# Second depthwise convolution of the first four images in two pairs, and the first pair's output products placed ahead of the third block's keys

## The chip, the cores and the metric

One Trainium2 chip. The batch of 128 images is split over 8 cores, 16 images each. Every core runs the same program on its own images with all parameters, and no core talks to another. The metric is device time in microseconds (us) of the slowest core. Engines are named as in the profile: PE (TensorE) with its weight loads PEld, DVE (VectorE), ACT (ScalarE), POOL (GpSimd), SP (the queue that issues all DMAs).

## The reference, cut to what matters

Input x is (128, 512, 14, 14) in fp32. With 4 heads of 128 channels:

```python
out = batchnorm(x)
qkv = einsum(w_qkv_pw, depthwise3x3(out, w_qkv_dw))      # 512 -> 3 x 512
q, k, v = split(qkv); k = bilinear_to_7(k); v = bilinear_to_7(v)
attn = softmax((q @ k^T + bias) * SCALE)                  # 196 x 49 per head
o = attn @ v
o = einsum(w_out_pw, depthwise3x3(o, w_out_dw)) + x       # residue
return einsum(w_mlp, relu(batchnorm(o))) + o
```

Each image so passes through a first depthwise convolution, an attention, a second depthwise convolution, an output product and an MLP product.

## The kernel before, in words

**Layout.** Channels lie on the 128 partitions in T = 4 channel tiles t. Images are worked in blocks. The first convolution and the keys use `BLOCKS` (L39): two blocks of two images (0 and 1), then three of four (2, 3, 4). "The third block" is block 2, images 4 to 7; "the fourth block" is block 3, images 8 to 11. Softmax and attention go by pairs p = 0 to 7. The second convolution uses `BLOCKS2` (L42): the 16 images as three groups of four and then a last group cut into an upper and a lower half of its rows. Output product and MLP product go by units u = 0 to 7, a pair of images each (the last two units are row halves).

**Depthwise convolutions.** For every channel tile ACT writes the first tap into PSUM (`first_tap1` L634, `first_tap2` L641), DVE adds eight taps with `scalar_tensor_tensor` (`conv`, L839), the eighth into `y_stage`. `conv(c, n, u)` is one half, that is two channel tiles interleaved tap by tap, 16 instructions. The order of halves is `CONV_ORDER` (L48); PSUM space and staging space are handed from each half to the one behind it in this list, so `first_tap` of a half waits for the half before it. In the first convolution of four-image blocks two channel tiles share `x_pad`, so `norm` (L602, batch norm of x into the padded tile) of tiles 2 and 3 waits for the half with tiles 0 and 1. Two channel tiles of block 0 are convolved on PE with diagonal weights (`conv_product`, L378).

**Attention.** `take_y` (ACT, L658) copies y, `bilinear` (POOL, L938 to L949) makes the 7x7 maps `yb`; PE makes keys (`keys`, L391), brings them back through the query weights (`back`, L421), scores (`scores`, L437) and values (`values`, L408). DVE adds the bias (L857), takes the row maximum (L861); POOL subtracts it (L960), ACT takes the exponential (`exp`, L697), DVE sums (`total`, L865) and inverts (`invert`, L872), POOL multiplies (`normalise`, L969), PE transposes (`turn`, L455), ACT copies (`take_pt`, L702), PE multiplies with the values (`attend`, L466), and ACT writes the result into the padded tensor `o_pad` (`take_pv`, L715), which the second convolution reads.

**Behind the second convolution.** `high2` (ACT, L655) and `low2` (POOL, L955) split y_stage in a high and a low part; `out_product` (PE, L490) makes three fp32r products for each of four input tiles; `take_out` (ACT, L727), `residual` (POOL, L974), `relu` (ACT, L732), `highh` (ACT, L741), `lowh` (POOL, L979), then `mlp` (PE, L503), `take_mlp` (L746) and `add_mlp` (POOL L984, in the last two units DVE L878), and `store`. The weights of values, output and MLP arrive as twelve raw chunks (`load_raw`, L564) that ACT and POOL split (`high_weights` L752, `low_weights` L990).

**What sets the order.** Each engine and SP has one list of steps written out by hand, and runs it in that order; a step that waits holds everything behind it on its engine. PE products alternate between two PSUM banks, and each waits until the product two places ahead of it was copied out. `busy` (L356) is a product without use, there to keep PE going.

## Time and profile before

| | |
|---|---|
| two runs shown | 343.49 and 355.05 us, median 349.27 |
| profiled execution | 342.24 us; span of its slowest core 340.4 us |
| spans of the 8 cores | 335.5 to 340.4 us |
| mean granted TensorE clock by core | 0.960 to 0.970 |
| busy: PE, DVE, POOL, ACT | 90%, 80%, 67%, 57% of the span |
| chain that ended last: PE, DVE, ACT | 65%, 14%, 7% |
| DMA | 25.14 MB, mean 74 GB/s |

The profiled execution took 342.24 us of which 340.4 us are the span from the first to the last instruction of the slowest core, so 1.84 us lie around it. The median of the two runs stands 7.0 us above the profiled execution, the lower run 1.25 us above it. A busy share is an average over stages; the chain of waits says which engine ended last in each.

### The profile page before, as it was taken

To read this page: it belongs to the slowest core of one execution; us is meant where nothing else is said; L and a number is where in the kernel's file an instruction comes from. 1 tells how busy PE (TensorE), PEld (TensorE's weight loads), DVE (VectorE), ACT (ScalarE), POOL (GpSimd) and SP (SyncE) were. 2 spreads that over 40 slices of the span, in tenths; PEclk is the share of its full clock that TensorE was granted. 3 is DMA by queue.
4 is the path that set the end of the run, shared out by engine and by line. 5 is a ranking of instruction groups with operands and counts; after the bars stand their busy time and mean duration, and the time that the engine had idled before them with its cause. 6 is when DMAs were issued, how large, how long until landed. Compare 5 with 4: busy or idle time off the path is not lost.

```text
span 340.4 us, 4859 instructions; the slowest of 8 cores (335.5 to 340.4 us)
## 1 busy us (share of the span) xinstructions
PE 306.9 (90%) x1686; PEld 274.6 (81%) x1686; DVE 273.6 (80%) x354; ACT 193.8 (57%) x345; POOL 228.4 (67%) x218
## 2 busy tenths in 40 slices
PE   5997988644999998899999999999999999999976
PEld 2547978423879887789899988989989899999966
DVE  4979879999799998999999999898753499970101
ACT  4275454834682459576665587666153687755230
POOL 6465664687382847987648889877077479898350
PEclk9997999955799999999999999999999999999979
DMA  7988021221004401000160800003005121421702
GB/s 169 214 251 160 7 81 62 78 78 31 0 2 120 165 0 50 1 0 26 45 193 8 248 5 2 2 0 118 3 0 151 51 60 41 127 70 26 204 20 84
DMA packets 17464, 25.14 MB, mean 74 GB/s; under 512 B 5694, under 2 KB 14112, under 8 KB 17184
## 3 DMA queue, kind: packets, MB, share of 16 engines
q1 hardware_dynamic: 17440, 24.82, 26.1%
q8 instruction: 14, 0.23, 0.3%
q14 instruction: 10, 0.08, 0.1%
HBM read 18.40 MB, written 6.42 MB: 73 GB/s over the span
## 4 chain that ended last, share of the span: by engine, by line
PE 65%; DVE 14%; ACT 7%; issue 5%; POOL 4%; DMA 3%; POOLq 0%; SPq 0%; ACTq 0%; DVEq 0%
PE mm_ps L486 33%; PE att_ps L450 11%; DVE conv_ps L839 10%; PE mm_ps L402 7%; PE mm_ps L433 7%; PE mm_ps L417 4%; DMA res<-w_v 2%; POOL y_stage L938 2%; PE att_ps L474 2%; DVE y_stage L839 2%; POOL y_stage L941 1%; ACT conv_ps L638 1%; ACT z_sb L622 1%; ACT y_sb L666 1%; DMA par<-params 1%
## 5 line engine op out<-in xcount | busy, mean ns | idle before, releaser
L839 DVE SCALAR_TENSOR_TENSOR conv_ps<-o_pad,par,conv_ps 128x784 f32<-128x784 f32 (+1 forms) x140 | 110.3, 870 | 11.7 <-ACT conv_ps L646 11.2
L839 DVE SCALAR_TENSOR_TENSOR conv_ps<-x_pad,par,conv_ps 128x784 f32<-128x784 f32 x84 | 80.5, 1026 | 2.0 <-ACT conv_ps L638 2.0
L486 PE MATMUL mm_ps<-h_hi,wm_hi 128*128 128x392 f32 x128 | 45.7, 357 | 2.6 <-POOL h_lo L979 2.0
L486 PE MATMUL mm_ps<-o_hi,wo_hi 128*128 128x392 f32 x128 | 45.2, 353 | 2.5 <-ACT z_sb L746 1.4
L450 PE MATMUL att_ps<-a_sb,y_sb 128*98 128x196 f32 x256 | 44.3, 329 | 1.3 <-ACT a_sb L691 1.3
L486 PE MATMUL mm_ps<-h_hi,wm_lo 128*128 128x392 f32 x128 | 44.1, 345 | 0.0
L486 PE MATMUL mm_ps<-h_lo,wm_hi 128*128 128x392 f32 x128 | 44.1, 345 | 0.0
L486 PE MATMUL mm_ps<-o_lo,wo_hi 128*128 128x392 f32 x128 | 43.7, 341 | 0.0
L486 PE MATMUL mm_ps<-o_hi,wo_lo 128*128 128x392 f32 x128 | 43.6, 341 | 0.0
L450 PEld LDWEIGHTS att_ps<-a_sb,y_sb 128*98 128x98 f32 x256 | 41.8, 165 | 2.1 <-ACT a_sb L691 1.6
L955 POOL TENSOR_TENSOR o_lo<-y_stage,o_hi 128x784 fp32r<-128x784 f32 (+1 forms) x20 | 28.2, 1424 | 19.7 <-ACT o_hi L655 19.7
L979 POOL TENSOR_TENSOR h_lo<-z_sb,h_hi 128x392 fp32r<-128x392 f32 x32 | 32.5, 1028 | 11.6 <-ACT h_hi L741 11.5
L974 POOL TENSOR_TENSOR res<-z_sb,res 128x392 f32<-128x392 f32 x32 | 32.6, 1027 | 7.2 <-ACT z_sb L727 3.8
L938 POOL TENSOR_TENSOR y_stage<-y_stage,par 128x784 f32<-128x784 f32 (+1 forms) x18 | 26.4, 1466 | 13.5 <-DVE y_stage L839 9.3
L402 PE MATMUL mm_ps<-yb,wk 128*128 128x196 f32 (+1 forms) x160 | 29.5, 349 | 2.8 <-POOL yb L949 2.8
L402 PEld LDWEIGHTS mm_ps<-yb,wk 128*128 128x128 f32 x160 | 28.0, 222 | 4.5 <-POOL yb L949 3.8
L433 PE MATMUL mm_ps<-k_sb,wq 128*128 128x196 f32 (+1 forms) x160 | 27.2, 314 | 2.9 <-issue 1.9
L732 ACT ACTIVATE z_sb<-res,bn_shift,bn_scale 128x392 f32<-128x392 f32 x32 | 22.4, 710 | 11.9 <-POOL res L974 11.8
L960 POOL TENSOR_TENSOR s_sb<-s_sb,row_max 98x784 f32<-98x784 f32 x8 | 12.2, 1521 | 24.7 <-DVE row_max L861 24.7
L486 PEld LDWEIGHTS mm_ps<-h_hi,wm_hi 128*128 128x128 f32 x128 | 24.5, 191 | 5.0 <-POOL h_lo L979 3.0
L433 PEld LDWEIGHTS mm_ps<-k_sb,wq 128*128 128x128 f32 x160 | 22.8, 190 | 6.7 <-issue 4.5
L878 DVE TENSOR_TENSOR res<-mm_ps,res 128x392 f32<-128x392 f32 x8 | 4.5, 567 | 29.2 <-PE mm_ps L486 29.2
(83 smaller groups left out, 620.5 us busy)
## 6 DMA issues: line engine op xcount, KB each, us to landing
res<-x SPq DMA_DIRECT2D x32, 196.0 KB, 3.2
out<-res SPq DMA_DIRECT2D x32, 196.0 KB, 2.0
x_in<-x SPq DMA_DIRECT2D x12, 392.0 KB, 4.7
x_in<-x SPq DMA_DIRECT2D x8, 196.0 KB, 5.2
wk<-w_k SPq DMA_DIRECT2D x1, 1024.0 KB, 8.3
res<-w_v SPq DMA_DIRECT2D x4, 256.0 KB, 6.7
wq<-w_q SPq DMA_DIRECT2D x1, 1024.0 KB, 12.3
res<-w_out SPq DMA_DIRECT2D x4, 256.0 KB, 5.7
```

Source lines behind the costliest of these rows:

```text
L402: last = nc.tensor.matmul(to[:, h * images * J:(h + 1) * images * J], wk[:, s, heads * k + h, :], yb[:, s, img % G:img % G + images, 0:J], ...
L417: last = nc.tensor.matmul(to[0:YW, :], y[:, s, :], w["v"][:, at:at + T * P], start=(s == 0 and m == 0), stop=(s == T - 1 and m == 2))
L433: last = nc.tensor.matmul(to[:, images * J * h:images * J * (h + 1)], wq[:, heads * half + h, s, :], k_sb[:, heads * half + h, at:at + ima ...
L450: last = nc.tensor.matmul(att_ps[0:HALF, i, HW * half:HW * (half + 1)], y_columns(n, s)[:, at:at + HALF], a_sb[:, s, (2 * p + i) % G, :], ...
L486: last = nc.tensor.matmul(to[:, 0:PAIR], w[name][:, at:at + P], r(s), start=(s == 0 and m == 0), stop=(s == T - 1 and m == 2))
L732: nc.scalar.activation(z_sb[:, u % 2, t, :], res[:, u % 2, t, :], ACT.Relu, bias=bn_shift[:, T + t:T + t + 1], scale=bn_scale[:, T + t:T + ...
L839: nc.vector.scalar_tensor_tensor(out=dst, in0=inner(pad, images, dy, dx, r0, rows), scalar=taps[:, 9 * t + step:9 * t + step + 1], in1=acc ...
L938: nc.gpsimd.tensor_tensor(by_row(bil, images), y, weights, ALU.mult).then_inc(bil_step, 1)
L955: nc.gpsimd.tensor_tensor(o_columns(o_lo, m, t), pixels(y_stage[:, t % 2, 0:G * rows * W], G), o_columns(o_hi, m, t).bitcast(F32), ALU.sub ...
L960: nc.gpsimd.tensor_tensor(s_rows, s_rows, wide(row_max), ALU.subtract).then_inc(sub_done, 1)
L974: nc.gpsimd.tensor_tensor(res[:, u % 2, t, :], z_sb[:, u % 2, t, :], res[:, u % 2, t, :], ALU.add).then_inc(r_done, 1)
L979: nc.gpsimd.tensor_tensor(h_lo[:, t, :], z_sb[:, u % 2, t, :], h_hi[:, t, :].bitcast(F32), ALU.subtract).then_inc(loh_done, 1)
```

## The change

The first group of four images in the second convolution becomes two blocks of a pair each, so `BLOCKS2` has six entries, and `o_pad` holds the two pairs side by side in two-image layout (2 x 1831 columns, where it was 3661). POOL clears the four-image layout's zero places anew once both pairs are convolved (`widen_o_pad`), and `take_pv` of pairs 2 and 3 waits for that. In `CONV_ORDER` the first pair's second convolution, (2, 0, 0) and (2, 0, 1), stands between the halves of the third block's first convolution, (1, 2, 0) and (1, 2, 1); the second pair's, (2, 1, 0) and (2, 1, 1), stands behind them and ahead of (1, 3, 0). The four output products of unit 0 stand ahead of `turn(1, 0)`, and with half of `mlp(0)` ahead of `keys(2)`. The lists of all engines and of SP are written anew; from `keys(3)` on they hold the same steps as before in nearly the same order. One more `busy` is issued in all (10 where there were 9), and none stands ahead of the first `conv_product`. The diff, its lists cut:

```diff
-BLOCKS2 = [(0, 0, H), (1, 0, H), (2, 0, H), (3, 0, RH), (3, RH, RH)]
+BLOCKS2 = [(0, 2, 0, H), (2, 2, 0, H), (4, 4, 0, H), (8, 4, 0, H), (12, 4, 0, RH), (12, 4, RH, RH)]
+BLOCK_OF_UNIT = [0, 1, 2, 2, 3, 3, 4, 5]
-CONV_ORDER = [(1, 0, 0), (1, 1, 0), (1, 1, 1), (1, 2, 0), (1, 2, 1), (2, 0, 0), (2, 0, 1), (1, 3, 0), (1, 3, 1),
-              (2, 1, 0), (2, 1, 1), (1, 4, 0), ...
+CONV_ORDER = [(1, 0, 0), (1, 1, 0), (1, 1, 1), (1, 2, 0), (2, 0, 0), (2, 0, 1), (1, 2, 1), (2, 1, 0), (2, 1, 1),
+              (1, 3, 0), (1, 3, 1), (2, 2, 0), (2, 2, 1), (1, 4, 0), ...
+def group_start(m):
+    return 2 * (BLOCKS2[m][0] // G)
...
-        o_pad = sb("o_pad", [P, HEADS * TILE4 + ROW4 + 1])
+        ROW2 = 2 * PITCH
+        OTILE2 = (H + 1) * ROW2
+        OPAIR = HEADS * OTILE2 + ROW2 + 1
+        o_pad = sb("o_pad", [P, 2 * OPAIR])
+        def o_tile(m, t):
+            return o_pad[:, OPAIR * m + OTILE2 * t:] if BLOCKS2[m][1] == 2 else o_pad[:, TILE4 * t:]
... (PE: out_product)
-                m = u // 2 if u < 2 * LAST else u - LAST
+                m = BLOCK_OF_UNIT[u]
-                    if t == 0 and (u % 2 == 0 or u > 2 * LAST):
+                    if t == 0 and m not in BLOCK_OF_UNIT[:u]:
                         pe.wait_ge(lo2_done, m * T + s + 1)
... (PE: order)
+            run(conv_product, 0, 2, 4); busy(0); busy(1); busy(2); keys(0, 0); run(back, 0); run(scores, 0, 0, 2)
+            keys(1, 0); values(0); run(back, 1, 0, 2); turn(0, 0); back(1, 2); attend(0, 0); back(1, 3); turn(0, 1)
+            run(scores, 1, 0, 2); values(1); attend(0, 1); run(out_product, 0); turn(1, 0); attend(1, 0); busy(3)
+            turn(1, 1); busy(4); busy(5); attend(1, 1); run(mlp, 0, 0, 2); run(keys, 2, 0, 2); mlp(0, 2)
+            run(back, 2, 0, 2); mlp(0, 3); run(back, 2, 2, 7); run(out_product, 1, 0, 2); back(2, 7)
+            run(scores, 2, 0, 2); values(2); run(scores, 3, 0, 2); run(turn, 2, 0, 2); values(3); out_product(1, 2)
+            run(attend, 2, 0, 2); busy(6); turn(3, 0); attend(3, 0); turn(3, 1); out_product(1, 3); busy(7); busy(8)
+            busy(9); attend(3, 1); run(keys, 3, 0, 2); mlp(1, 0); back(3, 0); mlp(1, 1); ...
+            ...; run(mlp, 5); run(out_product, 7, 0, 3); run(mlp, 6); out_product(7, 3); run(mlp, 7)
... (SP: order)
+            run(load_x, 0); run(load_x, 1, 0, 2); load_raw(0); load_raw(1); load_raw(2); load_wk(); load_raw(3)
+            run(load_x, 1, 2, 4); run(load_x, 2, 0, 2); load_wq(); load_raw(4); load_bias(); ...
... (ACT: first_tap2, high2 take images and tile from BLOCKS2 and o_tile; take_pv)
-                if p == 0:
+                if p < 2:
                     act.wait_ge(o_pad_zero, 1)
-                if p >= 2:
-                    wait_conv(act, 2, p // 2 - 1, hp, 1)
+                elif p < 4:
+                    act.wait_ge(o_pad_zero, 2)
+                else:
+                    wait_conv(act, 2, p // 2, hp, 1)
... (ACT: order)
+            run(norm, 0, 0, 3); run(first_tap1, 0, 0, 2); high_weights(0); high_weights(1); high_weights(2)
+            norm(0, 3); run(norm, 1, 0, 2); run(first_tap1, 1, 0, 2); norm(1, 2); run(take_y, 0, 0, 2); norm(1, 3)
+            run(take_y, 0, 2, 4); high_weights(3); run(first_tap1, 1, 2, 4); take_y(1, 0); high_yb(0); norm(2, 0)
+            take_k(0, 0); norm(2, 1); run(take_a, 0, 0, 2); take_y(1, 1); run(take_a, 0, 2, 4)
+            run(first_tap1, 2, 0, 2); high_weights(4); take_k(1, 0); exp(0); ...
+            high_weights(10); exp(1); high_weights(11); norm(2, 3); run(high2, 0, 0, 2); take_v(1); first_tap1(2, 2)
+            high2(0, 2); first_tap1(2, 3); high2(0, 3); take_out(0, 0); relu(0, 0); take_out(0, 1); highh(0, 0)
+            take_out(0, 2); relu(0, 1); highh(0, 1); take_pt(1, 0); relu(0, 2); take_out(0, 3); highh(0, 2)
+            take_pv(1, 0); first_tap2(1, 0); take_y(2, 2); first_tap2(1, 1); take_pt(1, 1); ...
... (DVE: order; conv's pad is o_tile(n, t) for c == 2)
-            conv(1, 0, 0); conv(1, 1, 0); conv(1, 1, 1); conv(1, 2, 0, 0, 4); add_bias(0); conv(1, 2, 0, 4, 6)
-            maximum(0); conv(1, 2, 0, 6, 10); total(0); conv(1, 2, 0, 10, 12); invert(0); ...
+            conv(1, 0, 0); conv(1, 1, 0); conv(1, 1, 1); conv(1, 2, 0, 0, 4); add_bias(0); maximum(0)
+            conv(1, 2, 0, 4, 6); total(0); invert(0); conv(1, 2, 0, 6, 16); conv(2, 0, 0, 0, 4); add_bias(1)
+            conv(2, 0, 0, 4, 10); maximum(1); conv(2, 0, 0, 10, 16); conv(2, 0, 1); total(1); conv(1, 2, 1, 0, 8)
+            invert(1); conv(1, 2, 1, 8, 16); conv(2, 1, 0); conv(2, 1, 1); conv(1, 3, 0); add_bias(2); maximum(2)
+            conv(1, 3, 1, 0, 2); total(2); invert(2); conv(1, 3, 1, 2, 6); add_bias(3); ...
... (POOL: new, and order)
+            def widen_o_pad():
+                wait_conv(pool, 2, 1, 1, 0)
+                wait_conv(pool, 2, 1, 1, 1)
+                whole = o_pad[:, :]
+                between = bass.AP(whole.tensor, whole.offset, [whole.ap[0], [TILE4, HEADS + 1], [1, ROW4]])
+                columns = bass.AP(whole.tensor, whole.offset, [whole.ap[0], [PITCH, 1 + HEADS * TILE4 // PITCH + G], [1, 1]])
+                nc.gpsimd.memset(between, 0.0).then_inc(o_rows_zero, 1)
+                pool.wait_ge(o_rows_zero, 1)
+                nc.gpsimd.memset(columns, 0.0).then_inc(o_pad_zero, 1)
+            low_weights(0); low_weights(1); low_weights(2); run(bilinear, 0); bilinear(1, 0); clear_o_pad()
+            run(bilinear, 1, 1, 4); low_weights(3); low_yb(0); less_max(0); low_weights(4); normalise(0); low_yb(1)
+            ...; low2(0, 0); low_weights(10); low2(0, 1); low_weights(11); run(low2, 0, 2, 4)
+            run(residual, 0, 0, 2); normalise(1); lowh(0, 0); ...; bilinear(2, 2); lowh(0, 3); bilinear(2, 3); ...
+            run(low2, 1, 2, 4); run(add_mlp, 0, 1, 3); run(residual, 1, 0, 2); widen_o_pad(); less_max(2); ...
```

The head of SP's list changes: `load_wk` (1 MB) moves from behind the first block's x to behind raw chunk 2, and the second block's tiles 2 and 3 move behind `load_wk` and raw chunk 3.

## Rows read from the trace of the kernel before

**Rows 1.** The page: span, busy times, GB/s moved in each fortieth.

```profile
span 340.4 us, 4859 instructions; the slowest of 8 cores (335.5 to 340.4 us)
...
PE 306.9 (90%) x1686; PEld 274.6 (81%) x1686; DVE 273.6 (80%) x354; ACT 193.8 (57%) x345; POOL 228.4 (67%) x218
...
GB/s 169 214 251 160 7 81 62 78 78 31 0 2 120 165 0 50 1 0 26 45 193 8 248 5 2 2 0 118 3 0 151 51 60 41 127 70 26 204 20 84
```

**Rows 2.** Two windows: PE, PEld, DVE, ACT, POOL busy, clock, DMA, GB/s.

```profile
153.80:324.70 170.90, 169.52 (x972) 160.36 (x973) 132.60 (x173) 102.02 (x189) 122.99 (x114) 1.00 0.23 69
7.79:146.45 138.66, 116.38 (x629) 97.17 (x628) 128.24 (x161) 80.00 (x137) 90.24 (x87) 0.91 0.30 81
```

**Rows 3.** Chain of waits: start us, us, engine, tile, line, count.

```profile
153.79 4.58 PE mm_ps L402 x26
158.37 4.27 PE mm_ps L486 x24
...
328.83 8.59 PE mm_ps L486 x39
```

**Rows 4.** Timeline, VectorE: start, us, line, tiles, count, idle before in brackets.

```profile
7.79 7.56 DVE L839 SCALAR_TENSOR_TENSOR conv_ps<-z_sb,par,conv_ps 128x392 f32<-128x392 f32 x14 [2.06 <-ACT conv_ps L638]
...
18.98 7.57 DVE L839 SCALAR_TENSOR_TENSOR conv_ps<-z_sb,par,conv_ps 128x392 f32<-128x392 f32 x14 [2.56 <-ACT conv_ps L638]
...
27.94 7.56 DVE L839 SCALAR_TENSOR_TENSOR conv_ps<-z_sb,par,conv_ps 128x392 f32<-128x392 f32 x14 [0.34 <-ACT conv_ps L638]
...
37.56 3.86 DVE L839 SCALAR_TENSOR_TENSOR conv_ps<-x_pad,par,conv_ps 128x784 f32<-128x784 f32 x4 [1.00 <-ACT conv_ps L638]
...
51.29 0.97 DVE L865 TENSOR_REDUCE row_sum<-s_sb 98x16 f32<-98x784 f32 x1 [2.27 <-ACT s_sb L697]
...
76.19 13.28 DVE L839 SCALAR_TENSOR_TENSOR conv_ps<-o_pad,par,conv_ps 128x784 f32<-128x784 f32 x14
...
93.57 13.28 DVE L839 SCALAR_TENSOR_TENSOR conv_ps<-o_pad,par,conv_ps 128x784 f32<-128x784 f32 x14 [2.22 <-ACT conv_ps L646]
...
130.64 13.28 DVE L839 SCALAR_TENSOR_TENSOR conv_ps<-x_pad,par,conv_ps 128x784 f32<-128x784 f32 x14 [0.87 <-ACT conv_ps L638]
...
145.50 1.03 DVE L839 SCALAR_TENSOR_TENSOR y_stage<-x_pad,par,conv_ps 128x784 f32<-128x784 f32 x1 [0.65 <-POOL yb L949]
```

**Rows 5.** Timeline of ScalarE.

```profile
17.83 0.63 ACT L752 ACTIVATE wv_hi<-res 128x512 fp32r<-128x512 f32 x1 [4.28 <-DMA res<-w_v]
...
49.10 1.28 ACT L697 ACT_TABLE_LOAD   x1
50.39 0.87 ACT L697 ACTIVATE s_sb<-s_sb 98x784 f32<-98x784 f32 x1
```

**Rows 6.** Timeline of GpSimd, last bilinear of the fourth block.

```profile
150.31 1.73 POOL L938 TENSOR_TENSOR y_stage<-y_stage,par 128x784 f32<-128x784 f32 x1 [0.21 <-ACT y_sb L666]
```

**Rows 7.** Timeline of TensorE.

```profile
26.98 4.77 PE L402 MATMUL mm_ps<-yb,wk 128*128 128x98 f32 x26 [1.63 <-POOL yb L949]
...
73.50 0.91 PE L463 MATMUL mm_ps<-ident,s_sb 98*128 98x98 f32 x4
80.14 1.68 PE L474 MATMUL att_ps<-pt_sb,v_sb 49*128 49x196 f32 x8 [5.73 <-ACT pt_sb L702]
```

**Rows 8.** Windows, columns as rows 2, where TensorE idles and resumes.

```profile
76.00:80.00 4.00, 0.00 (x0) 0.00 (x0) 3.95 (x6) 3.98 (x8) 2.11 (x3) 0.50 0.26 69
...
88.00:90.00 2.00, 2.00 (x9) 2.00 (x9) 2.00 (x3) 1.13 (x2) 0.29 (x1) 0.66 0.00 0
```

**Rows 9.** Groups by form: busy us, mean ns of one, idle before.

```profile
L727 ACT ACTIVATE z_sb<-mm_ps 128x392 f32<-128x392 f32 x32 | 15.7, 493 | 20.2 <-PE mm_ps L486 20.1
L715 ACT ACTIVATE o_pad<-att_ps 128x392 f32<-128x392 f32 x32 | 14.5, 509 | 9.2 <-PE att_ps L474 9.1
...
L969 POOL TENSOR_TENSOR s_sb<-s_sb,row_inv 98x784 f32<-98x784 f32 x8 | 12.2, 1520 | 11.3 <-DVE row_inv L872 10.0 <-ACT z_sb L727 1.3
...
L622 ACT ACTIVATE z_sb<-x_in,bn_shift,bn_scale 128x392 f32<-128x392 f32 x8 | 5.7, 721 | 4.4 <-DMA x_in<-x 2.5 <-DVE bn_shift L902 1.9
```

More of the change, by code:

```diff
@@ new lines, in _ @@
+            take_pv(3, 0); take_y(3, 2); run(first_tap2, 2, 0, 2); take_pt(3, 1); take_y(3, 3); norm(4, 0)
+            highh(1, 1); take_out(1, 3); relu(1, 2); highh(1, 2); take_k(3, 0); high_yb(4); relu(1, 3); highh(1, 3)
+            take_k(3, 1); norm(4, 1); take_pv(3, 1); take_mlp(1, 0); take_a(3, 0); run(first_tap2, 2, 2, 4)
+            take_mlp(1, 1); run(take_a, 3, 1, 5); high2(2, 0); take_a(3, 5); take_mlp(1, 2); high2(2, 1)
+            run(take_a, 3, 6, 8); first_tap1(4, 0); high2(2, 2); first_tap1(4, 1); take_v(4); high2(2, 3)
@@ L809, in _ @@
+            highh(7, 1); take_out(7, 3); highh(7, 2); relu(7, 3); highh(7, 3)
         @block.vector
```

221 lines of the change are left out of this document (100 added, 121 removed).

## The prediction

> **What bounds the kernel now.** I read the page first: PE is busy for 90% of the 340.4 us span, DVE for 80% [rows 1]. The two shares belong to different stages, which two windows show [rows 2]. From 153.8 to 324.7 us PE is busy for 169.5 of 170.9 us: there only PE's amount of work counts. From 7.79 to 146.45 us DVE is busy for 128.2 of 138.7 us, PE for 116.4: there the convolutions set the pace. The chain of waits joins them [rows 3]: the last inputs of `keys(3)` arrive at 153.79 us, and from there it runs through PE to the end, 186.6 us later. So I ask two things: when does `keys(3)` get its inputs after the change, and does PE have less to do behind it?
>
> The second has a short answer. Ahead of `keys(3)` both lists have the output products of units 0 and 1 and the MLP of unit 0; behind it both have all four products of `mlp(1)` and everything later. The output products that are moved ahead of `keys(2)` were ahead of `keys(3)` already. Filling PE's holes early takes nothing from the stage in which PE is the bound. A shift of `keys(3)` therefore reaches the end one to one, and all of the sum is DVE's position.
>
> **The change part by part**, as shifts of the moment at which DVE ends (1, 3, 1), 146.5 us now [rows 4].
>
> *Pairs instead of fours.* A half of a two-image block takes 27.94 - 18.98 - 0.34 = 8.62 us, a half of a four-image block 93.57 - 2.22 - 76.19 = 15.16 us [rows 4]. Two of the former replace one of the latter, twice: 2 x (17.24 - 15.16) = +4.2 us. This has one answer, since shape and operands are those of the rows. The rows say why: 14 pair taps in 7.56 us are 0.540 us each, 14 four-image taps in 13.28 us are 0.949, so two small ones cost 0.13 us more than one large. The Trainium skill has a rule that speaks against such a cut (VectorE: DVE Perf Modes, section "The TRN2 errata — SBUF-src ops pay a fixed extra latency per instruction"): every instruction pays a fixed term, measured there at about 150 cycles of 0.96 GHz, so many small tiles pay it many times. By it, as an estimate, 32 more instructions would cost 5.0 us instead of 4.2.
>
> *The first 40 us.* ACT now does three norms ahead of the first taps, one more than before: +0.7 (0.72 us, [rows 9]). The wait of 2.56 us ahead of (1, 1, 0) came from ACT standing 4.28 us for a raw chunk that was behind the 1 MB of keys' weights [rows 4, 5]. Now three chunks stand ahead of these weights. Parameters, x and three chunks are 2.15 MB; at the rates of the first slices (169 and 214 GB/s, [rows 1]) they land by 12 us, by 13.5 with the pause until SP may issue; then 0.6 + 3 x 0.72 us to the last norm, 16.3, and DVE's first half ends at 17.1. So the wait falls to 0.3: -2.3. But the second block's tiles 2 and 3 now stand behind those weights, and ACT takes their norms ahead of `take_y(0, 2)` and `take_y(0, 3)`, which the last two bilinears need. `keys(0, 0)` had them at 26.98 us [rows 7]; I take 27.8. The first taps of (1, 2, 0) stand behind `take_a(0, 3)`, thus behind these keys, so (1, 2, 0) starts 0.85 us later than 37.56, and the wait ahead of it grows from 1.00 to 3.4. The start nets +0.85. Bounds: -1.6 if the DMAs come early enough for everything, +4 if ACT again stands 4.28 us for a chunk.
>
> *Softmax of pair 0.* `total(0)` waited 2.27 us for an exponential that stood behind copies and a table load of 1.28 us [rows 4, 5]. It is moved right behind `take_k(1, 0)`, but DVE asks for it four taps earlier: I take 2.5, +0.25 (0 to 3.8, the four taps).
>
> *The first pair's convolution.* It needs `take_pv(0, 0)`, about 54 us, and DVE gets there at 59, having ten taps to cover the chain. What is left is the turnaround of a PSUM half, which a pair-sized tap doesn't cover: 0.34 us [rows 4] at each of three new boundaries, less small ones of before: +0.9. The wait of 2.22 us ahead of the half at 93.57 us, whose first taps stood on ACT behind the third block's keys, goes: -2.2.
>
> *The second pair's convolution.* This is the new wait. `turn(1, 0)` stands behind the four output products of unit 0, and these behind the last `low2` of pair 0 (about 82.5 us), before which PE is empty for some 15 us. Where PE stands empty before, at 76 to 80 us, its granted clock is 0.5 of full speed, the 1.2 GHz level, and it comes back only at 88 to 90 us, 8 us after PE resumes [rows 8]. A product takes 4.27 / 2 = 2.14 us at full speed [rows 3]; with its last quarter for the first, one at half speed and two at full, the four end at 92. `normalise` (1.52 us, [rows 9]) is done by then. Turn and attention take up to 0.91 and 1.68 us at the half clock [rows 7]; ACT's copy into `o_pad` (2 x 0.51) stands behind `relu(0, 2)`, `take_out(0, 3)` (0.49) and `highh(0, 2)` [rows 9], thus about 95.7 us, and `take_y(2, 2)` stands between the two first taps. DVE ends (1, 2, 1) at 95.3 and loses 2.1 us. Bounds: 0.3 (the turnaround alone) to 6, near the 5.73 us that `attend` waited when ACT did its copy behind other work [rows 7].
>
> *Then* (1, 3, 0) and (1, 3, 1): the wait of 0.87 us between them [rows 4] is covered by the bias and the maximum of pair 2, -0.9, but `scores(2)` stands on PE behind the first two products of unit 1, and I find it 1.2 us late: +1.2 (0 to 4). The 0.65 us at 145.50 is nearly gone: -0.5. `widen_o_pad` on POOL writes 300 and 245 columns; nothing waits behind it for several us. Its cover is the time until pair 2's attention; without it it costs below 1 us.
>
> Sum: 4.2 + 0.85 + 0.25 + 0.9 - 2.2 + 2.1 - 0.9 + 1.2 - 0.5 = +5.9 for DVE. From the fourth block's y to its keys there were 146.53 - 1.03 - 0.65 = 144.85 to 153.79 = 8.9 us, ACT having other work ahead of the last `take_y` [rows 4, 6]. Now it is 1.0 + 3.3 + 3.5 = 7.8, from the bilinear of 153.79 - 150.31 = 3.5 us, and the y of tile 2 comes at 144.85 + 6.4 = 151.3 (without the -0.5, which is tile 3's). `keys(3)`: 159.1, +5.3 us. The tail hardly moves: three products of unit 7 ahead of `mlp(6)` instead of two, but `highh(7, 0)` must still wait for the end of `mlp(6)`, so the 4 us hole ahead of 328.83 us only shrinks by what one product no longer covers: -0.2, left out. Span 340.4 + 5.3 = 345.7; with 1.84 us around it 347.5 us, against 342.24 for the profiled execution. The lower of the two runs shown is 1.25 us above that execution and the median 7.0; I do not take the median for the level, and predict 348.
>
> **The rivals.**
> *DVE's waits close: faster.* DVE idles 10.4 us in its stage [rows 2], and the new order puts other work into several of these waits. If the waits at 37.56, `total(0)` and (2, 1, 0) close too, 342.24 + 4.2 - 10.4 = 336.0; each us that stays comes on top. It decides at 6.2 us of waits in all: below, the kernel is faster. For it: 2.22 + 2.56 surely have other causes than DVE. Against it: new waits take their place by the orders on ACT and PE. A time of 336 to 340. Chance 0.15.
> *Pair 1's chain holds DVE: clearly slower.* The same place as my 2.1 us. If the half clock lasts through all four output products they take 17.1 us, not 9.6, and DVE waits 7.5 us more: 355. It crosses 2% from a wait of about 5 us ahead of (2, 1, 0). For it: the clock of [rows 8]; against it: four products are the work that brought it back there. Chance 0.2, 351 to 355.
> *The start is later.* The queries' weights leave after the third block's first x; they took 12.3 us to land when others stood ahead of them, and `back(0)` wants them at 33. If 4 us late: 351. Chance 0.05.
> *Nothing.* The early gains just pay for the pairs: 342 to 344. Chance 0.1.
>
> **How the numbers follow.** The forecast, 345 to 351, has 0.5. About 2% (7 us) is what can be told from no change. A quarter of the forecast's cases lies above 2%, with nearly all of the second rival and the third: 0.34 slower. Faster by 2% needs nearly all of DVE's waits gone: half of the first rival, 0.08. Within 2%: 0.58. The range leaves out the best part of the first rival and the top of the second: 339 to 355; the likeliest case's own is 344 to 351.
>
> **What would show it.** `conv_ps` and `y_stage` from `o_pad` at 128x392, 128 instructions in all where there were 64, a half in 8.6 us. The first half's follower at 17 to 18 us, (1, 2, 0) at 38.4. A window in which DVE waits about 2 us for L646's first taps, near 96 us, with PE's clock at 0.5 before it. `keys(3)`'s last inputs near 159 us, and PE then without holes. If `keys(3)` comes before 153.8, or DVE's waits to that point are below 6.2 us, the forecast is wrong; if the time between `keys(3)` and the end is not 186.6 us within 2, my reading of the second stage is.

## The result, and the profile after

The changed kernel took 347.47 us (median of 11 runs, 345.74 to 348.45). The ratio to the kernel before, measured beside it, is 1.0118 with a 95% interval of 1.0083 to 1.0153: slower by 1.2%, inside the 2%, but clearly not the same. In some executions, whatever the kernel, cores show a lower granted clock and the time is longer, so the ratio compares only executions without that (341.78 to 343.73 us before, mean 343.15, against a mean of 347.21), and below only cores are read that kept their clock in the stretch in question. The profiled execution took 348.09 us.

First the page of after, its span, the busy times of PE and DVE and the group of the second convolution:

```profile
span 346.3 us, 4922 instructions; the slowest of 8 cores (341.8 to 346.3 us)
...
PE 306.5 (89%) x1688; PEld 275.3 (79%) x1688; DVE 278.1 (80%) x386; ACT 195.1 (56%) x353; POOL 229.8 (66%) x224
...
L859 DVE SCALAR_TENSOR_TENSOR conv_ps<-o_pad,par,conv_ps 128x392 f32<-128x392 f32 (+1 forms) x168 | 114.3, 762 | 13.4 <-ACT conv_ps L657 12.7
```

PE's work is the same, DVE's has grown by 278.1 - 273.6 = 4.5 us with 32 instructions more [rows 1]: 0.14 us each, a little above the 0.13 of the rows. The Trainium skill (VectorE: DVE Perf Modes, section "The TRN2 errata — SBUF-src ops pay a fixed extra latency per instruction") puts the fixed term at about 150 cycles, from which the estimate was 5.0 us; the trace lies between it and the rows' 4.2. DVE's timeline on core 0 (start, us, tile, count, idle before in brackets):

```profile
20.36 7.57 DVE L859 SCALAR_TENSOR_TENSOR conv_ps<-z_sb,par,conv_ps 128x392 f32<-128x392 f32 x14 [3.35 <-ACT conv_ps L649]
...
39.24 0.62 DVE L859 SCALAR_TENSOR_TENSOR y_stage<-z_sb,par,conv_ps 128x392 f32<-128x392 f32 x1 [2.04 <-issue]
42.72 3.86 DVE L859 SCALAR_TENSOR_TENSOR conv_ps<-x_pad,par,conv_ps 128x784 f32<-128x784 f32 x4 [2.85 <-ACT conv_ps L649]
...
52.96 0.97 DVE L885 TENSOR_REDUCE row_sum<-s_sb 98x16 f32<-98x784 f32 x1 [2.40 <-ACT s_sb L708]
...
74.18 7.57 DVE L859 SCALAR_TENSOR_TENSOR conv_ps<-o_pad,par,conv_ps 128x392 f32<-128x392 f32 x14
81.66 1.15 DVE L859 SCALAR_TENSOR_TENSOR y_stage<-o_pad,par,conv_ps 128x392 f32<-128x392 f32 x2
...
99.81 7.03 DVE L859 SCALAR_TENSOR_TENSOR conv_ps<-o_pad,par,conv_ps 128x392 f32<-128x392 f32 x13 [0.43 <-ACT conv_ps L657]
...
117.17 13.28 DVE L859 SCALAR_TENSOR_TENSOR conv_ps<-x_pad,par,conv_ps 128x784 f32<-128x784 f32 x14 [0.51 <-ACT conv_ps L649]
...
153.63 1.03 DVE L859 SCALAR_TENSOR_TENSOR y_stage<-x_pad,par,conv_ps 128x784 f32<-128x784 f32 x1 [0.46 <-POOL yb L968]
```

(1, 3, 1) ends at 154.66 us, 8.1 later than in [rows 4]: 5.2 of them are there when (1, 2, 0) starts, at 42.72 instead of 37.56, and 3.0 come behind it. Two windows give the stages of [rows 2] (PE, PEld, DVE, ACT, POOL busy, clock, DMA share, GB/s), and the chain gives `keys(3)` and the end:

```profile
7.79:154.66 146.87, 122.39 (x650) 104.37 (x650) 132.86 (x192) 83.36 (x148) 95.76 (x98) 0.91 0.27 81
161.20:327.00 165.80, 165.25 (x945) 155.40 (x946) 132.36 (x172) 100.60 (x188) 116.51 (x107) 1.00 0.20 60
```

```profile
161.16 4.58 PE mm_ps L415 x26
...
335.99 7.28 PE mm_ps L499 x39
```

The slowest core stood 7.4 us later at `keys(3)` and needed 185.1 us from there to its end. It was core 0, where before it had been core 3, so I took the same marks on every core; medians over the 8 cores:

| us | before | after | difference |
|---|---|---|---|
| (1, 2, 0) starts | 36.14 | 39.2 | +3.1 |
| from there to the last inputs of `keys(3)` ("the middle") | 115.4 | 118.5 | +3.1 |
| last inputs of `keys(3)` | 151.63 | 157.89 | +6.3 |
| from there to the end ("the tail") | 186.56 | 185.67 | -0.9 |
| span | 338.2 | 343.4 | +5.2 |

So there are two losses of the same size, and the stage in which I expected a new wait, ahead of (2, 1, 0), shows 0.43 us. The loss in the middle is DVE's own work: there it is busy for 113.1 us in the median (109.6 before) and idle for 5.3 (5.7 before). In the first 40 us, the head, ACT stood 7.04 us for the first raw chunk on core 0, and the two behind it came late as well:

```profile
15.91 0.63 ACT L770 ACTIVATE wv_hi<-res 128x512 fp32r<-128x512 f32 x1 [7.04 <-DMA res<-w_v]
16.75 1.28 ACT L770 ACTIVATE wv_hi<-res 128x512 fp32r<-128x512 f32 x2 [0.21 <-DMA res<-w_v]
```

What follows from such a wait is seen between two cores. ACT's norms stand behind all three chunks, the third of which landed at 17.50 us on core 2 and at 16.55 on core 1, and PE's `conv_product` waits for them. First core 2, then core 1 (PE's timeline, and each time the window 18 to 22 us):

```profile
18.92 9.03 PE L399 MATMUL mm_ps<-z_sb,o_pad 128*128 128x392 f32 x18 [3.15 <-ACT z_sb L633]
...
29.76 0.81 PE L415 MATMUL mm_ps<-yb,wk 128*128 128x98 f32 x6
```

```profile
18.00:22.00 4.00, 3.08 (x5) 1.85 (x6) 1.51 (x3) 3.78 (x8) 3.84 (x5) 0.50 0.69 215
```

```profile
17.97 6.17 PE L399 MATMUL mm_ps<-z_sb,o_pad 128*128 128x392 f32 x18 [1.53 <-ACT z_sb L633]
...
25.95 0.81 PE L415 MATMUL mm_ps<-yb,wk 128*128 128x98 f32 x6
```

```profile
18.00:22.00 4.00, 4.00 (x13) 2.32 (x14) 2.46 (x5) 3.61 (x8) 3.70 (x5) 1.00 0.86 285
```

A norm 0.95 us later, and the products at the half clock (0.50, the 1.2 GHz level) behind a longer hole, put the first keys 3.8 us later: 29.76 against 25.95, and (1, 2, 0) 2.3 us. Five of the eight cores were like core 2. Core 0 took its half clock later, in `keys(0, 0)` (4.60 us for the last 26 matmuls, where the others took 3.14) and in `back(0)` (3.79 at full clock):

```profile
34.50 6.85 PE L446 MATMUL mm_ps<-k_sb,wq 128*128 128x98 f32 x32 [0.64 <-issue]
...
83.05 0.70 PE L499 MATMUL mm_ps<-o_hi,wo_hi 128*128 128x392 f32 x1 [14.38 <-POOL wm_lo L1009]
```

```profile
83.00:87.00 4.00, 3.95 (x12) 3.76 (x13) 4.00 (x5) 1.94 (x4) 1.92 (x2) 0.50 0.71 223
87.00:91.00 4.00, 4.00 (x20) 4.00 (x19) 4.00 (x5) 2.00 (x4) 1.17 (x2) 0.79 0.47 179
91.00:95.00 4.00, 3.79 (x24) 3.56 (x22) 4.00 (x7) 1.95 (x5) 4.00 (x4) 1.00 0.01 4
```

The last row of the timeline and the three windows are the foretold hole ahead of unit 0's products: 14.38 us without work, half clock, and full again from 91 us on. What ended the hole was POOL's split of the last raw chunk (`wm_lo`), for which the first `out_product` waits as well, and not `low2`. The half clock was as foretold, its price was not.

### The profile page after: what moved, and what is told of

The parts are those of the page before. It is cut to its first block, busy times and chain, and to the rows that moved or that the text cites. A ratio compares the mean times of both kernels' runs of the same rounds, so it can differ in the third digit from the quotient of the medians.

```text
span 346.3 us, 4922 instructions; the slowest of 8 cores (341.8 to 346.3 us)
## 1 busy us (share of the span) xinstructions
PE 306.5 (89%) x1688; PEld 275.3 (79%) x1688; DVE 278.1 (80%) x386; ACT 195.1 (56%) x353; POOL 229.8 (66%) x224
## 4 chain that ended last, share of the span: by engine, by line
PE 68%; DVE 13%; POOL 7%; ACT 4%; DMA 3%; issue 3%; POOLq 0%; SPq 0%; ACTq 0%; DVEq 0%
PE mm_ps L499 35%; PE att_ps L463 11%; DVE conv_ps L859 9%; PE mm_ps L446 7%; PE mm_ps L415 7%; PE mm_ps L430 4%; DMA res<-w_v 3%; POOL y_stage L957 2%; PE att_ps L487 2%; POOL y_stage L960 1%; DVE y_stage L859 1%; POOL h_lo L998 1%; PE mm_ps L476 1%; DVE row_sum L885 1%; POOL yb L968 1%
## 5 line engine op out<-in xcount | busy, mean ns | idle before, releaser
L859 DVE SCALAR_TENSOR_TENSOR conv_ps<-o_pad,par,conv_ps 128x392 f32<-128x392 f32 (+1 forms) x168 | 114.3, 762 | 13.4 <-ACT conv_ps L657 12.7
L974 POOL TENSOR_TENSOR o_lo<-y_stage,o_hi 128x392 fp32r<-128x392 f32 (+1 forms) x24 | 29.1, 1218 | 35.9 <-ACT o_hi L666 35.9
L499 PE MATMUL mm_ps<-o_lo,wo_hi 128*128 128x392 f32 x128 | 44.7, 349 | 0.0
L499 PE MATMUL mm_ps<-o_hi,wo_lo 128*128 128x392 f32 x128 | 44.6, 348 | 0.0
L499 PEld LDWEIGHTS mm_ps<-o_hi,wo_hi 128*128 128x128 f32 x128 | 24.8, 194 | 15.9 <-POOL wm_lo L1009 14.7
L446 PE MATMUL mm_ps<-k_sb,wq 128*128 128x196 f32 (+1 forms) x160 | 30.6, 340 | 1.5 <-ACT v_sb L691 0.7
L446 PEld LDWEIGHTS mm_ps<-k_sb,wq 128*128 128x128 f32 x160 | 26.3, 216 | 4.9 <-issue 4.2
L415 PE MATMUL mm_ps<-yb,wk 128*128 128x196 f32 (+1 forms) x160 | 26.0, 322 | 2.4 <-POOL yb L968 2.4
L859 DVE SCALAR_TENSOR_TENSOR conv_ps<-z_sb,par,conv_ps 128x392 f32<-128x392 f32 x42 | 22.7, 625 | 6.4 <-ACT conv_ps L649 6.3
L415 PEld LDWEIGHTS mm_ps<-yb,wk 128*128 128x128 f32 x160 | 24.7, 202 | 3.6 <-POOL yb L968 2.8
```

What stands on the lines that cost most here:

```text
L415: last = nc.tensor.matmul(to[:, h * images * J:(h + 1) * images * J], wk[:, s, heads * k + h, :], yb[:, s, img % G:img % G + images, 0:J], ...
L446: last = nc.tensor.matmul(to[:, images * J * h:images * J * (h + 1)], wq[:, heads * half + h, s, :], k_sb[:, heads * half + h, at:at + ima ...
L499: last = nc.tensor.matmul(to[:, 0:PAIR], w[name][:, at:at + P], r(s), start=(s == 0 and m == 0), stop=(s == T - 1 and m == 2))
L859: nc.vector.scalar_tensor_tensor(out=dst, in0=inner(pad, images, dy, dx, r0, rows), scalar=taps[:, 9 * t + step:9 * t + step + 1], in1=acc ...
L974: nc.gpsimd.tensor_tensor(o_columns(o_lo, m, t), pixels(y_stage[:, t % 2, 0:images * rows * W], images), o_columns(o_hi, m, t).bitcast(F32 ...
```

## The experiments

**Which part costs what.** My theory: the pair form costs its instructions (about 3 us), the new order of the first 40 us the rest, and the products that were moved ahead nothing. The rivals: everything is the head, or the moved products hold DVE.

b_pairs is the kernel before, in its order, with pairs instead of the group of four:

```diff
-CONV_ORDER = [..., (1, 2, 1), (2, 0, 0), (2, 0, 1), (1, 3, 0), (1, 3, 1), (2, 1, 0), ...]
+CONV_ORDER = [..., (1, 2, 1), (2, 0, 0), (2, 0, 1), (2, 1, 0), (2, 1, 1), (1, 3, 0), (1, 3, 1), ...]
```

> The kernel before with its first four images convolved pair by pair in the second convolution, the order of all other work as before (first pair's two halves, then the second pair's, ahead of the fourth block). Theory (DVE's position passes to the end one to one): the pair form adds 4.2 us on DVE, three turnarounds about 0.4, and the 2.2 us wait for first taps behind the third block's keys goes, since another half lies there: the last inputs of the fourth block's keys 2 to 3 us later on the median core (151.6 before), time +0.7% (0.4 to 1.0). Rival 1 (the order is what costs, the form is hidden): 0. Rival 2 (the form costs all of it): +1.2% and more.

> The pair form alone in the order of the kernel before, timed. The first look gave keys(3) 2.8 us later than before on the same cores. If the pair form costs its instructions' fixed term and nothing else, the time is 2.5 to 3.5 us above before (ratio 1.007 to 1.010). If the change's whole loss is the pair form, it is 4 to 5.5 us above before; if it costs nothing that shows at the end, within 1 us.

On the six cores at full clock the middle took 118.2 to 119.1 us, and the last inputs of `keys(3)` came at 154.6 in the median, 2.8 us later than on the same cores of before. Timed again, its ratio was 1.0131 (1.0061 to 1.0201), which holds both 1.007 and the change's own 1.0118 and so decides nothing; four cores of that run had a middle of 118.0 to 118.9. So the pair form alone makes the middle 118.4 us (DVE busy for 113.9 of them), and the changed kernel with all its moves has 118.5. The cores of one execution differ by about 1 us, so what can be said of the moves of `out_product`, of half of `mlp(0)` and of two halves of the second convolution is that together they gained nothing that shows.

a_head was meant as the changed kernel with the lists of the first 40 us as before; a_wk has the keys' weights behind two more x tiles:

```diff
-run(load_x, 0); run(load_x, 1, 0, 2); load_raw(0); load_raw(1); load_raw(2); load_wk(); load_raw(3)
-run(load_x, 1, 2, 4); run(load_x, 2, 0, 2); load_wq(); load_raw(4);
+run(load_x, 0); run(load_x, 1, 0, 2); load_raw(0); load_raw(1); load_raw(2)
+run(load_x, 1, 2, 4); load_wk(); load_raw(3); run(load_x, 2, 0, 2); load_wq(); load_raw(4);
```

> The changed kernel with the first 40 us laid out as before: keys' weights loaded right behind the first x, one raw chunk and not three ahead of the second block's norms on ACT, fillers ahead of the PE convolution, bilinears first on POOL. Theory (half of the loss is in the head): (1, 2, 0) starts at 36 on the median core instead of 39.2, the fourth block's keys get their last inputs 3 us earlier (155 instead of 157.9), time 0.8 to 1.0% below the changed kernel, thus +0.3 to +0.5% on the kernel before. Rival (the head is made good by later waits): no change against the changed kernel, +1.2% on the kernel before.

> The changed kernel with one change in SP's list: the 1 MB of keys' weights leave behind the second block's tiles 2 and 3, not ahead of raw chunk 3. Theory (DMAs in flight share the engines, so the weights slow the three chunks that were issued ahead of them): raw chunks 0 to 2 land by 13 us instead of 16 to 17.5, (1, 1, 0) starts by 18 instead of 20.3, and the keys' weights still land before 28. Rival (DMAs land in the order of issue, the chunks are late for their own bytes): chunks land at 16 as before, no gain. Time: theory -0.5% against the changed kernel, rival 0.

To tell a list from the scatter of executions, I pooled the start of (1, 2, 0) over the profiles, eight cores each (up to that point all cores can be read): 36.05 us in the median of four kernels with before's lists in the head (b_pairs, b_pairs2, b_warm, b_best), 37.5 of six with after's (the cuts below), 37.8 for a_head and 37.45 for a_wk. So after's lists cost 1.5 us. The execution profiled as "after" had 1.7 more; 0.9 of them were there when (1, 1, 0) started (20.4 in the median, 19.5 in the six), before any half clock of `conv_product`, which then met five of its eight cores and 12 of the 48 others. Neither experiment gained anything at (1, 2, 0), and their times (359.79 to 369.88 and 359.51 to 373.26 us, beside 354.96 to 370.78 of before) do not separate them. In a_wk the keys' weights (1 MB) are no longer right behind the three chunks, which are issued at the same place: the third landed at 15.1 us in the median (14.0 to 16.3), in after at 17.4 (16.6 to 18.6) and in the six at 16.5 (14.7 to 17.5), and (1, 1, 0) started at 18.1, 1.4 earlier than in the six. The first chunk shows no such shift: 13.6 us in the median of a_wk and of the six. Then the queries' weights became the limit (core 7, PE):

```profile
33.92 6.83 PE L446 MATMUL mm_ps<-k_sb,wq 128*128 128x98 f32 x32 [3.77 <-DMA wq<-w_q]
```

a_head shows a hole of 3.22 us ahead of `back(0)` on core 0, followed by 5.41 us of `back(0)` where it takes 3.79 at full clock. But the queries' weights had landed on core 0 at 22.4 us. ACT stood for the third raw chunk, ahead of the copy of the keys, as on core 2, where the hole was 4.72 us:

```profile
30.44 0.63 ACT L771 ACTIVATE wv_hi<-res 128x512 fp32r<-128x512 f32 x1 [5.83 <-DMA res<-w_v]
```

Here a_head's SP list is not that of before: raw chunks 3 and 4 stand right behind this chunk, where before had a tile of x. It took 6.3 us from issue to landing in the median (4.3 to 8.8) instead of 4.5 (4.0 to 5.8), and (1, 2, 0) started at 34.1 us on core 4, where it landed first (23.7), and at 42.2 on core 2, where it landed last (30.4). So a_head is no test of the head as a whole, and which step of after's lists costs the 1.5 us stays open.

**The same head in the kernel before.** b_raw is the kernel before with `load_raw(0)` ahead of `load_wk()`; b_rw has four more fillers ahead of `keys(0, 0)`; a_busy is the changed kernel with the fillers ahead of `conv_product` as before.

```diff
-run(load_x, 0); load_wk(); run(load_x, 1); load_raw(0); load_raw(1);
+run(load_x, 0); load_raw(0); load_wk(); run(load_x, 1); load_raw(1);
```

> The kernel before with the first raw chunk of weights ahead of the keys' weights in the SP queue and nothing else changed. ScalarE stood 4.28 us for this chunk. If transfers were served in the order of issue, the chunk would land at 12 to 13 us instead of 17.8, and VectorE's wait of 2.56 us ahead of (1, 1, 0) would close: (1, 1, 0) at 16.0, and (1, 2, 0) 0 to 1.5 us earlier than 36.1. If transfers in flight share the DMA engines, so that the keys' weights slow the chunk wherever it stands, the chunk lands at 16 or later, and nothing is gained; the keys' weights come later, and (1, 2, 0) may start up to 1 us later.

> The kernel before with the first raw chunk ahead of the keys' weights and nothing else changed, timed. VectorE's wait ahead of (1, 1, 0) was gone on four cores of the first look (16.23 instead of 18.3). Cores whose clock stays full in back(0) end 1.5 to 2 us earlier, the others do not; the time is that of the slowest core: 0 to 1 us less than before, or 1 to 2 us more if the half clock meets more cores than before.

> The kernel before with the first raw chunk ahead of the keys' weights, and four more fillers on TensorE (4 x 0.33 us) ahead of keys(0, 0), where TensorE stood idle and the granted clock fell to 0.50 in back(0) on some cores. There the last inputs of keys(3) came at 153.4 to 153.5 us, on the others at 148.0 to 148.1. If the idle time ahead of keys(0, 0) is what brings the half clock, all cores without a disturbed clock show keys(3) at 148 to 149.5 and spans of 335 to 337 us, and the time falls to 337 to 339 us (before: 342). If the clock falls in spite of the fillers, some cores stay at 153 and the time is that of before.

> The changed kernel with the fillers ahead of the PE convolution as in the kernel before (5 ahead, one between, two behind). Theory (without them the first PE convolution runs in part at the half clock): the first nine diagonal products take 6.2 us instead of 8.9 and the cores on which back(0) ran at the half clock (6.9 us instead of 3.8 on core 0) get it at full clock; the slowest core gains up to 3 us, the median core below 1, time -0.2% (0 to -0.7). Rival: PE has slack here and nothing changes, 0.

In a_busy the first `conv_product` took 6.09 us on every core, where after had 7.57 to 9.01, and (1, 2, 0) still started at 37.8 in the median: PE has slack there, as the rival said. In b_raw the chunk landed at 8.0 to 11.6 us, earlier than either forecast. In b_raw and b_raw2 (1, 1, 0) starts at 16.5 and 16.7 us in the median, where before had 18.3, and (1, 2, 0) at 34.5, 1.6 earlier than with before's lists. Then the cores part. Cores 5 and 4 of b_raw, PE's timeline:

```profile
24.93 3.14 PE L402 MATMUL mm_ps<-yb,wk 128*128 128x98 f32 x26 [0.20 <-POOL yb L949]
```

```profile
26.38 4.77 PE L402 MATMUL mm_ps<-yb,wk 128*128 128x98 f32 x26 [1.63 <-POOL yb L949]
```

and the window 28 to 30 us of core 4:

```profile
28.00:30.00 2.00, 2.00 (x11) 2.00 (x11) 2.00 (x4) 1.11 (x3) 1.70 (x4) 0.50 0.99 174
```

Core 5, which waited 0.20 us for the last `yb`, kept its clock and had the inputs of `keys(3)` at 148.0; core 4, which waited 1.63 us, fell to 0.50 and had them at 153.4. Not all of these 5.4 us come from the slow keys: (1, 1, 0) had started at 16.23 on core 5 and at 17.71 on core 4, (1, 2, 0) at 34.06 and 36.97, and the middle of 116.4 us instead of 113.9 is also found on cores 6 and 7 (115.6 and 116.3), whose keys were fast. Over all 18 profiles `keys(0, 0)` took over 4 us on 21 of 144 cores; all of them had waited 1.49 us or more, and 17 others with such a wait kept 3.14.

The fillers behind `conv_product` don't cure it: in a_busy core 6 waited 1.72 us, ran the keys in 4.53 and `back(0)` in 6.92. The four fillers right ahead of the keys do. In b_rw no core waits, and `keys(0, 0)` and `back(0)` run at full clock on all eight (core 4, PE):

```profile
26.18 3.71 PE L402 MATMUL mm_ps<-yb,wk 128*128 128x98 f32 x32
30.52 3.79 PE L433 MATMUL mm_ps<-k_sb,wq 128*128 128x98 f32 x32 [0.64 <-issue]
```

Their price is that (1, 2, 0) starts at 35.9 in the median (35.6 to 36.7), where b_raw and b_raw2 had 34.5 (34.0 to 39.3). Whether `keys(3)` gains, the profile can't say, as the clock of all its cores in 90 to 150 us was 0.81 to 0.88. The time was above before's, 1.0097 (1.0019 to 1.0175), with 356.65 to 361.07 us, and the forecast of 337 to 339 missed. b_raw2 took 355.72 to 362.1 us beside 352.88 to 370.73 of before, and of the four cores of b_raw at full clock to the end two had a span of 334.6 and 336.3 us and two 340.0 and 341.6, where before's slowest had 340.4: what earns 1.6 us at 35 us didn't show at the slowest core.

**What bounds the middle.** The moved products gave nothing although PE has holes; is DVE alone the bound? a_dve2 (and a_dve, the same cut, which decides nothing since all its cores had a clock of 0.81 from 90 to 150 us, middle 127 to 130) shortens four taps of each tile of the second pair:

```diff
+if (c, n) == (2, 1) and 2 <= step <= 5:
+    few = 1      # one row of the 14
```

> The changed kernel with four of the eight taps in each half of the second pair's convolution cut to one row of pixels (the output of images 2 and 3 leaves these taps out for all other rows): 16 DVE instructions of 0.54 us shrink to 0.1 to 0.2. Theory (DVE alone sets the fourth block's keys): from the start of (1, 2, 0) to the last inputs of keys(3) 118.5 us becomes 112.5 to 113, 185 to 186.6 us from there to the end as before. Rival (PE is full from 101 to 141 us and holds scores(2) and scores(3)): 116.5 to 118, the gain turns into waits of the bias additions.

> The changed kernel with four taps of each tile of the second pair's convolution cut to one row of the 14 (left out, so that the output is not the reference's): 16 instructions of VectorE become short, some 16 x 0.35 = 5.6 us less for it, and TensorE keeps all of its work. If VectorE alone sets the pace of the middle, the time from the start of (1, 2, 0) to the last inputs of keys(3) falls from 118.5 to about 113 us. If TensorE's orders and clock are a second bound close behind, it falls by less than 3 us, and waits of VectorE on copies behind TensorE's products show where it went.

On the two cores at full clock the middle was 118.1 and 118.3 us, though DVE was busy for only 107.2 of them, 5.9 less than in after. DVE's timeline on core 4 shows the time come back as waits:

```profile
100.49 0.62 DVE L862 SCALAR_TENSOR_TENSOR y_stage<-o_pad,par,conv_ps 128x392 f32<-128x392 f32 x1 [2.95 <-POOL yb L971]
...
110.42 13.28 DVE L862 SCALAR_TENSOR_TENSOR conv_ps<-x_pad,par,conv_ps 128x784 f32<-128x784 f32 x14 [2.80 <-ACT conv_ps L649]
```

2.95 us for the staging space that POOL frees with its bilinears, 2.80 us for first taps that stand on ACT behind copies of `back(2)`. In after these waits are 0 and 0.51. So work that is added to DVE lengthens the middle (b_pairs), but work taken from it does not come back here. My theory for it was two bounds at one height, DVE's list and PE's. a_both therefore also leaves only one of the three terms of unit 1's products, between `keys(2)` and `keys(3)`; a_cut0 does so with unit 0. Such a cut leaves 16 of the unit's 48 matmuls, 32 x 0.178 = 5.7 us less; the expectations that speak of one term left out mean this.

> The changed kernel with both cuts in the middle stage: four taps of each tile of the second pair's convolution on one row only (5.6 us less for VectorE) and one of three terms of unit 1's output products (5.7 us less for TensorE between keys(2) and keys(3)); both leave work out, so the output is not the reference's. Cutting VectorE alone brought nothing: 118.1 us from the start of (1, 2, 0) to the last inputs of keys(3) where it was 118.5. If VectorE and TensorE's list are two bounds at the same height there, cutting both gives 3 to 5.5 us: 113 to 115.5. If a chain of single steps (copies, bilinear, scores, softmax) holds the middle, it stays at 117 or more.

> The changed kernel with one of the three terms of each output product of unit 0 (left out, so that unit 0's output is not the reference's): 5.7 us less work for TensorE where the product now stands, ahead of turn(1, 0). If VectorE sets the pace up to keys(3), only its wait of 0.43 us ahead of (2, 1, 0) can close and keys(3) comes 0 to 0.5 us earlier (118.5 us from the start of (1, 2, 0) becomes 118.0 to 118.5). If the products that were moved ahead of keys(2) cost the middle something, because TensorE is a second bound there, it comes 2 to 5 us earlier.

The gain did not come: the middle of a_both was 119.8 to 121.3 us on six cores, none better than 118.5. Core 5, windows of the last stretch ahead of `keys(3)`, and PE's timeline:

```profile
140.00:150.00 10.00, 5.92 (x32) 3.86 (x30) 8.72 (x11) 6.27 (x13) 7.88 (x8) 0.83 0.00 0
150.00:158.00 8.00, 6.18 (x23) 3.84 (x24) 7.45 (x8) 4.54 (x8) 7.52 (x8) 0.79 0.25 75
```

```profile
142.69 1.52 PE L487 MATMUL att_ps<-pt_sb,v_sb 49*128 49x196 f32 x8 [2.66 <-ACT o_pad L734]
...
151.82 2.99 PE L376 MATMUL mm_ps<-ident 128*98 128x392 f32 x6 [2.61 <-ACT pt_sb L714]
```

Two things hold the middle beside DVE: a chain of single steps (bilinear of the third block, `keys(2)`, `back(2)`, ACT's copies, first taps of (1, 3, 0); softmax, transposes and attention of pairs 2 and 3), and the clock, which fell to 0.83 and 0.79 where PE had been given less to do. From 150 to 158 us all eight cores of a_both stood at 0.50 to 0.79, all of after at 1.00. As the clock fell with the cut, a_both does not show whether PE's list is a second bound; it shows that less work for both gained nothing. In a_cut0 all cores had 0.78 from 90 to 150 us (middle 127 to 130), and it decides nothing.

**What bounds the tail.** a_cut2 cuts unit 2's output products to one term of three (right behind `keys(3)`), a_cut6 those of unit 6 (near the end), 5.7 us of PE each:

```diff
-for m, (w, r) in enumerate([(w_hi, hi), (w_hi, lo), (w_lo, hi)]):
+terms = [(w_hi, hi)] if cut else [(w_hi, hi), (w_hi, lo), (w_lo, hi)]
```

> The changed kernel with the four output products of unit 2 (behind keys(3)) made of one of their three terms: 32 matmuls of 0.178 us less, 5.7 us (the output of unit 2 leaves two terms out). Theory (PE alone is the bound behind keys(3)): 185 to 186.6 us from keys(3) to the end become 179.3 to 180.9. Rival (another engine is close behind): less than 3 us.

> The changed kernel with one of the three terms of each output product of unit 6 (12 of its 36 matmuls' work is left, so its output is not the reference's): 5.7 us less work for TensorE, at the very end of its list, behind the last keys. The cut in unit 2 gave nothing. If VectorE and TensorE are both close to their limit only until the last block's keys, and TensorE alone sets the pace from there, this cut comes out in full: the time from the last inputs of keys(3) to the end falls from 185.7 to 180 us, and the span to some 337.7 us. If something other than TensorE holds the end as well, the tail stays within 1 us of 185.7.

The tails were 184.9 and 186.5 us on two cores of a_cut2, 184.9 to 187.5 on four of a_cut6 (after: 185.1 to 186.6): no gain from either, against my expectation both times. The same window of core 5, first in after and then in a_cut2, shows that DVE had been full all along, and PE only empties:

```profile
155.00:200.00 45.00, 44.23 (x250) 41.72 (x251) 44.45 (x49) 26.17 (x46) 27.08 (x25) 1.00 0.27 76
```

```profile
155.00:200.00 45.00, 40.68 (x227) 36.90 (x228) 44.78 (x49) 28.05 (x48) 27.67 (x25) 1.00 0.22 65
```

In a_cut6 the chain of waits on core 7 leaves PE and goes through the softmax and the last second convolution, with PE waiting at its end:

```profile
270.15 6.57 DVE conv_ps L860 x13
278.90 6.57 DVE conv_ps L860 x13
287.65 6.57 DVE conv_ps L860 x13
297.63 0.69 ACT z_sb L751
298.76 25.05 PE mm_ps L500 x132
```

```profile
297.26 1.44 PE L500 MATMUL mm_ps<-o_hi,wo_hi 128*128 128x392 f32 x4 [1.57 <-ACT z_sb L746]
```

In after PE runs 52.30 us of products there without a wait (from 277.35). At both places a second path of nearly the same length runs beside PE's; a PE that is 99.7% busy (165.25 of 165.80 us) tells of one of them only.

**Could before be bettered in the hole of PE?** b_warm puts 12 fillers between the attentions of pairs 0 and 1 of the kernel before, in the hole of [rows 8]; b_best adds an earlier exponential and the first taps ahead of the third block's keys.

> The kernel before with 12 useless products more on PE, in the holes between the first pair's and the second pair's attention (67 to 80 us). Theory: PE's clock is at full when keys(2) start, these keys end 2.2 us earlier, ACT so comes earlier to the first taps for the half at 93.57 us, the wait of 2.2 us falls to about 0.5, and the time between the start of (1, 2, 0) and the last inputs of keys(3), 115.4 us on the median core, falls by 1.7 to 2: time -0.5%. Rival (the wait for the first taps has nothing to do with PE's clock, or DVE finds scores(2) late instead): 115.4 stays, 0.

> The kernel before with the same 12 fillers, with the first taps of the half at 93.57 us put ahead of the third block's copies of keys on ACT, and with the first exponential put two copies earlier. Theory: -2.2 us from the first taps, -1.8 us from the exponential (DVE's wait at 51.29 us goes from 2.27 to 0.5), the fillers keep PE's side from taking the place: 115.4 us becomes 111.5 to 112.5, time -0.9 to -1.1%. Rival (PE, with a wait of only 0.29 us ahead of the last part of keys(3), is the second bound close behind DVE): 114.5, time -0.3%.

b_warm: the clock in 60 to 90 us rose (0.95 on core 6, where the same core of before had 0.66), but in 120 to 150 it was 0.78 where before had 1.00, and the middle was 117.1 instead of 115.4. No core kept its clock to 150 us, so the fillers' gain can't be read. Nor do they explain the 0.78: b_raw2, which has none of them, shows it on cores 4 to 6, and b_best, which has all twelve, does not on core 2 (PE, PEld, DVE, ACT, POOL busy, clock, DMA share, GB/s):

```profile
60.00:90.00 30.00, 22.83 (x108) 15.50 (x108) 29.96 (x34) 16.30 (x30) 21.34 (x20) 0.94 0.12 37
120.00:150.00 30.00, 26.32 (x156) 22.70 (x155) 28.46 (x31) 21.63 (x40) 21.30 (x20) 1.00 0.05 14
```

b_best, on the two cores at full clock, had a middle of 120.8 and 122.3, 5 to 7 us worse: the keys' copies now stand behind the first taps on ACT, and DVE waits 5.58 us for the scores of pair 2, for which it did not wait before (core 2):

```profile
109.52 0.98 DVE L862 TENSOR_TENSOR s_sb<-att_ps,bias_sb 98x784 f32<-98x784 f32 x1 [5.58 <-PE att_ps L450]
```

No version here is shown to be faster than the kernel before.

**What the parts add up to.** +3.0 from the pair form (b_pairs), +1.5 from the lists of the head (the pooled starts) and -0.9 in the tail, whose cause no run here shows, give 3.6 us, where the means of the timed executions differ by 347.21 - 343.15 = 4.1.

## Why the prediction was right and where it was wrong

**The level, wrong.** The sum gave +5.3 us over the profiled execution, 347.5 against 342.24, a ratio of 1.015; measured was 1.0118, and +5.2 us in the median of the spans. The step that failed is "I do not take the median for the level, and predict 348": the median of the two runs shown was 349.27, and a forecast of 348 beside it reads as a slight gain, though all of its working said a loss, and a loss is what was measured. The two runs lay 11.6 us apart; before's level in the comparison was 343.15 us, near the lower of them, and the shift had to be put on that base. 348.0 stands 0.5 us from the 347.47 measured, which is luck of the level as much as of the sum.

**Pairs instead of fours, right for DVE.** +4.2 foretold; a pair half takes 82.81 - 74.18 = 8.63 us, and DVE's whole busy time grew 4.5. Of it 3.0 reached `keys(3)` in b_pairs.

**The first 40 us, wrong.** Foretold +0.85 net, (1, 2, 0) at 38.4; measured +3.1 in the median and 42.72 us on the slowest core. The failed term is "so the wait falls to 0.3": it was 3.35 us. The three chunks were to land by 13.5 us, and the third landed at 17.4 in the median. The bytes ahead of it had been summed as if nothing behind them took a share; without the 1 MB right behind it, it landed at 15.1 (a_wk), 2.3 us earlier than in after and 1.4 earlier than in the six other kernels with its lists; the rest of the 3.9 us is open. The bound of +4 "if ACT again stands 4.28 us for a chunk" was the case that came, with 7.04. And the half clock behind a short hole of PE had no term at all; of the 1.7 us by which this execution lay above the others with the same lists, 0.9 were already there when (1, 1, 0) started, and that the half clock is the rest is argued, not shown by a run.

**Softmax of pair 0, right.** 2.40 us against 2.5.

**The first pair's convolution, half right.** The 2.22 us went. The three new turnarounds at +0.9 were nearly nothing: behind the half that ends at 74.06 the next starts at 74.18.

**The wait ahead of (2, 1, 0), mis-sized.** 2.1 foretold (0.3 to 6), 0.43 measured, the turnaround alone. The chain ran as described, products ending at 94.3 (92 foretold) and the attention's copy starting at 96.8 instead of 95.7, but DVE ended (1, 2, 1) at 98.8 instead of 95.3, late from the head, and the wait was gone. The terms were added as if independent; a delay ahead of a wait is paid out of the wait.

**The rest of the middle, too much.** "scores(2) 1.2 us late" did not show (`total(2)` waited 0.44 us, which had not been foretold). From (1, 2, 0) to the inputs of `keys(3)` the sum had 5.3 - 0.85 = +4.45, measured +3.1. The head was 2.25 too low, the middle 1.35 too high, the tail 0.9 too high: that +5.3 and +5.2 agree is their sum, not a proof of each.

**From y to `keys(3)`, right.** 7.8 us foretold; 161.16 - 153.17 = 8.0.

**The tail, number nearly right, reason wrong.** 186.6 "within 2": it was 185.7. But "there only PE's amount of work counts" did not hold in a_cut2 and a_cut6. Nothing of PE's amount was changed here, so the false reading cost nothing this time.

**The rivals.** "DVE's waits close" decided at 6.2 us of waits: DVE idled 146.87 - 132.86 = 14.0 us in its stage, more than the 10.4 before. "Pair 1's chain holds DVE" did not come: the clock was back by 91 us. "The start is later" was the right place with another transfer (the raw chunks; the queries' weights that it named held `back(0)` in a_wk, not in after, where the gap ahead of it is 0.63 us), and had only 0.05.
